# Vacant expert slots left out of the row gathers of a mixture-of-experts stage, on eight cores

## The chip, the cores and the metric

The kernel runs on the 8 cores of one Trainium2 chip. Cores 0 to 3 (die 0) take the first batch, cores 4 to 7 (die 1) the second. No core waits for another: each computes the first layer for all 1024 tokens of its batch and the second for its own 256 queries. The metric is the device time of the slowest core in microseconds (us).

## What is computed

Two layers, each x + s * silu(g), with s a kind of attention and g a feed-forward network of the layer-normed x. The change touches the feed-forward network of the first layer, a mixture of 32 experts of which each token takes 6:

```python
idx, w = _route(xf, Wr, br)                 # 6 of 32 experts for each token
gate = jnp.zeros((T, E), w.dtype).at[jnp.arange(T)[:, None], idx].add(w)
def step(acc, ew):
    w1, w2, g = ew
    h = jnp.square(jax.nn.relu(xf @ w1.T)) @ w2.T
    return (acc + g[:, None] * h, None)
acc, _ = jax.lax.scan(step, jnp.zeros_like(xf), (W1, W2, gate.T))
shared = jnp.square(jax.nn.relu(hidden_tensor @ Ws1.T)) @ Ws2.T
return shared + moe_out
```

A core has T = 1024 tokens of 512 numbers, E = 32 experts with 256 hidden units, K = 6 choices a token. Linear attention over chunks, then the second layer (softmax attention, a ternary feed-forward network) follow.

## The kernel before

`route_and_shared` computes the router's scores, picks the experts and gives each choice a slot. Expert e owns a block of BS = 256 slots, two tiles of P = 128 (BT = 2), so slot 256 e + i belongs to the i-th token, in the core's order, that chose e. The slots of a block are filled from the first on. Choices beyond the 256th would go to 23 further blocks (MORE), computed by a second call of `experts` behind a branch on their count. A matmul of one-hot matrices (L413) makes the list of tokens: for each slot the token's number, times one, summed. A slot that nobody took gets the sum of nothing, 0, the number of token 0. The list lies in PSUM, 128 partitions by 110 tiles, and L526 copies it as whole numbers into `m_tokens`.

`experts` then runs the 32 blocks as a pipeline over all engines. For block i:

- SP loads the 1 MB of the expert's weights into a ring of three stages, `m_ex_stage` (L608). The load for block i + 5 stands in SP's program ahead of the store of block i.
- GpSimd (POOL) gathers the token rows by the list, one indirect DMA of 128 rows for each half of a block (L642), out of `rows_scratch` in DRAM. A row is 2 KB: the high and low float16 halves of 512 numbers. `ex_xg` is a ring of eight tiles, so a gather waits until the tile of four blocks earlier has been transposed (semaphore `turned`).
- TensorE (PE) transposes the two tiles (L780), multiplies by the first weights (24 matmuls of 256 columns: each product is three matmuls of high and low halves, helper `split_product`, L59 to L61), then by the second (12 matmuls of 512 columns).
- ScalarE (ACT) and VectorE (DVE) split the weights into high and low halves (L663, L719), copy the transposes out of PSUM (`ex_xT`, L669 and L726), apply relu and square, split again, and copy a half of the result each into `ex_y` (L689, L741).
- SP stores `ex_y`, 512 KB, to `y_scratch` (L618). `ex_y` has two buffers, so the copy for block i waits until the store of block i - 2 has landed.

The order of each engine's work is the order in which the functions are written. ACT does, for block i: the weight split of i + 2, the transposes' copy of i + 2, relu and square of i + 1, and then the result of i. While it stands at a result it can't do the copy of the next transposes, and PE, whose next transposes need that PSUM bank, stands as well. In the odd blocks 1 to 9 ACT and DVE also split the weights of the linear attention (`side_high`, `side_low`).

Behind the experts each token's six result rows are gathered from `y_scratch` in `linear_attention` (L943, 48 gathers of 128 rows of 2 KB); slots that nobody took are never read. Loads and stores of SP go through one DMA queue (q1), POOL's gathers through another (q0), and both through the same 16 DMA engines.

Of the kernel before, what the change touches and what calls it, by code (L numbers as in the profile page):

```python
# [10 lines left out]
ALU = mybir.AluOpType  # L11
# [3 lines left out]
P = 128  # L15
BATCH, T, D = 2, 1024, 512
# [5 lines left out]
NJ = T // P  # L22
EPS = 1e-5

E, M = 32, 256
# [13 lines left out]
BT = BS // P  # L39
MORE = K * T // (BS + 1)  # L40
NB_ALL = E + MORE
SLOTS = E * BS
TILES = NB_ALL * BS // P

F = 2048
SCALE_ROUTE = 2.5
# [176 lines left out]
def route_and_shared(nc, m):  # L223
# [4 lines left out]
    with ctx:  # L228
        sb = lambda name, shape, dt=F32: ctx.enter_context(nc.sbuf_tensor("rt_" + name, shape, dt))
# [26 lines left out]
        low = sb("low", [P, NJ, K], F16)  # L256
        onehot_high = sb("onehot_high", [P, NJ, K, TILES], F16)
        onehot_low = sb("onehot_low", [P, NJ, K, P], F16)
# [6 lines left out]
        token = m.kept.token  # L265
# [4 lines left out]
        square = sb("square", [P, SHARED, MC * BS])  # L270
        hh = sb("hh", [P, 2, SHARED, MC * BS], F16)
        hl = sb("hl", [P, 2, SHARED, MC * BS], F16)
        loaded, tables_loaded, split = sem("loaded"), sem("tables_loaded"), sem("split")
        logits_done, step, sig = sem("logits_done"), sem("step"), sem("sig")
        masked, placed, paired, listed = sem("masked"), sem("placed"), sem("paired"), sem("listed")
# [3 lines left out]
        LOGIT, PLACE, UP, DOWN = 0, 1, 2, 6  # L279
# [75 lines left out]
        def _(pe):  # L355
# [54 lines left out]
            for j in range(NJ):  # L410
                pe.wait_ge(paired, j + 1)
                for k in range(K):
                    mm = pe.matmul(m.bank[:, LOGIT, 0:TILES], onehot_low[:, j, k, :], onehot_high[:, j, k, :],  # L413
                                   start=(j == 0 and k == 0), stop=(j == NJ - 1 and k == K - 1))
# [3 lines left out]
        def _(dve):  # L418
            n = [0]

            def then(ins):

                n[0] += 1
                ins.then_inc(step, 1)
                dve.wait_ge(step, n[0])
# [91 lines left out]
            for j in range(NJ):  # L517
                dve.tensor_tensor(onehot_low[:, j], iota[:, :].unsqueeze(1).broadcast_to([P, K, P]),
                                  low[:, j, :].unsqueeze(2).broadcast_to([P, K, P]), ALU.is_equal)
                then(dve.tensor_tensor(onehot_high[:, j], iota[:, 0:TILES].unsqueeze(1).broadcast_to([P, K, TILES]),  # L520
                                       high[:, j, :].unsqueeze(2).broadcast_to([P, K, TILES]), ALU.is_equal))
                dve.tensor_scalar(onehot_high[:, j], onehot_high[:, j], token[:, j:j + 1], None,
                                  ALU.mult).then_inc(paired, 1)

            dve.wait_ge(listed, 1)
            dve.tensor_copy(m.tokens[:, :], m.bank[:, LOGIT, 0:TILES])  # L526


def finish_routing(dve, m):


    k = m.kept
    n = [0]

    def then(ins):
        n[0] += 1
        ins.then_inc(k.step, 1)
        dve.wait_ge(k.step, n[0])

    then(dve.tensor_tensor(k.owner[:, :, :], k.upto[:, :].unsqueeze(1).broadcast_to([P, MORE, E]),  # L540
                           k.number[:, :].unsqueeze(2).broadcast_to([P, MORE, E]), ALU.is_le))
    then(dve.tensor_reduce(k.owners[:, :], k.owner[:, :, :], AX.X, ALU.add))
    then(dve.tensor_scalar(k.owners[:, :], k.owners[:, :], float(E - 1), float(P), ALU.min, ALU.mult))
    dve.tensor_scalar(m.more_rows[:, :], k.owners[:, :], k.token[:, 0:1], None, ALU.add)
    dve.tensor_copy(m.more_count[:, :], k.upto[:, E - 1:E])
    then(dve.tensor_tensor(k.same[:, :, :, :], k.slot[:, :, :].unsqueeze(2).broadcast_to([P, NJ, K, E]),
                           k.top[:, :, 0:K].unsqueeze(3).broadcast_to([P, NJ, K, E]), ALU.is_equal))
    then(dve.tensor_tensor(k.same[:, :, :, :], k.same[:, :, :, :],
                           k.gate[:, :, :].unsqueeze(2).broadcast_to([P, NJ, K, E]), ALU.mult))
    then(dve.tensor_reduce(k.gates[:, :, :], k.same[:, :, :, :], AX.X, ALU.add))  # L550

    dve.tensor_scalar(m.slots[:, :, :], k.top[:, :, 0:K], float(SLOTS), -1.0, ALU.min, ALU.add)
    then(dve.scalar_tensor_tensor(m.gates[:, :, :], k.top[:, :, 0:K], float(SLOTS), k.gates[:, :, :], ALU.is_le,
                                  ALU.mult))
    dve.tensor_tensor(m.more_gates[:, :, :], k.gates[:, :, :], m.gates[:, :, :], ALU.subtract)
    dve.tensor_scalar(m.more_slots[:, :, :], k.top[:, :, 0:K], float(SLOTS + 1), float(-SLOTS - 1), ALU.max,
                      ALU.add)


def experts(nc, m, tag, blocks, further):  # L560
# [4 lines left out]
    with ctx:  # L565
        sb = lambda name, shape, dt=F32: ctx.enter_context(nc.sbuf_tensor(f"{tag}_{name}", shape, dt))
        sem = lambda name: m.sem(f"{tag}_{name}")
        n = len(blocks)
        AHEAD, WR, SR = 4, 3, m.ex_ring
        EARLIER = 2  # L570
        XR = AHEAD * BT
        stage = m.ex_stage
# [50 lines left out]
        @block.gpsimd  # L623
        def _(pool):
            weights = m.d["WE"].rearrange("e p w -> (e p) w")

            def gather_weights(i):
                if i >= SR:
                    pool.wait_ge(w_hi, i - SR + 1)
                    pool.wait_ge(w_lo, i - SR + 1)  # L630
                b = blocks[i] - E
                pool.indirect_dma_start(stage[:, i % SR, :], None, weights,
                                        bass.IndirectOffsetOnAxis(ap=m.more_rows[:, b:b + 1], axis=0)
                                        ).then_inc(staged[i % SR], 16)

            def gather(i):
                for half in range(BT):
                    t = i * BT + half
                    if t >= XR:
                        pool.wait_ge(turned, t - XR + 1)  # L640
                    at = blocks[i] * BT + half
                    pool.indirect_dma_start(xg[:, t % XR, :], None, m.rows_dram,  # L642
                                            bass.IndirectOffsetOnAxis(ap=m.tokens[:, at:at + 1], axis=0)
                                            ).then_inc(gathered[t % XR], 16)

            if further:
                for i in range(SR):
                    gather_weights(i)
            for i in range(AHEAD):
                gather(i)  # L650
            for i in range(n):
                if further and i + SR < n:
                    gather_weights(i + SR)
                if i + AHEAD < n:
                    gather(i + AHEAD)
# [60 lines left out]
        def _(dve):  # L716
# [33 lines left out]
            if not further:  # L750
                finish_routing(dve, m)
# [1102 lines left out]
def program(nc, d, out):  # L1854
# [3 lines left out]
    with ExitStack() as ctx:  # L1858
        def sb(name, shape, dt=F32, on=ctx):
            return on.enter_context(nc.sbuf_tensor("m_" + name, shape, dt))  # L1860
# [30 lines left out]
        with ExitStack() as first:  # L1891
# [8 lines left out]
            m.more_gates = sb("more_gates", [P, NJ, K], F32, first)  # L1900
            m.tokens = sb("tokens", [P, TILES], U32, first)
            m.more_rows = sb("more_rows", [P, MORE], U32, first)
# [88 lines left out]
def constants(part):  # L1991

    f, h = np.float32, np.float16
    c = {"ident": np.eye(P, dtype=f), "ident16": np.eye(P, dtype=h)}
    c["tri"] = np.triu(np.ones((P, P), h), 1)
    c["ones"] = np.ones((P, P), h)
    every = lambda row, dt=f: np.broadcast_to(np.asarray(row, dt), (P,) + np.shape(row))
    c["iota"] = every(np.arange(P), h)
    c["earlier"] = every(np.tril(np.ones((E, E)), -1))
    c["first_slot"] = every(np.arange(E) * BS)  # L2000
    c["to_more"] = every(E * BS - BS - np.arange(E) * BS)
    c["token"] = np.arange(T).reshape(NJ, P).T.astype(f)
    c["number"] = every(np.arange(MORE))
    c["block_mask"] = np.kron(np.eye(HG, dtype=f), np.ones((DK, DK), f))
    tokens = order(part)
    t = tokens.astype(f)[:, None]
    inv = (f(1.0) / f(10000.0) ** (np.arange(HALF, dtype=f) / f(HALF))).astype(f)
    ang = (t * inv[None, :]).astype(f)
    cos, sin = np.cos(ang).astype(f), np.sin(ang).astype(f)
    c["cos0"] = cos.reshape(NB, P, HALF).transpose(1, 0, 2)  # L2010
    c["sin0"] = np.stack([-sin, sin], 1).reshape(NB, P, 2, HALF).transpose(1, 0, 2, 3)
    inv = (f(1.0) / f(10000.0) ** (np.arange(0, HD, 2, dtype=f) / f(HD))).astype(f)
    ang = (t * inv[None, :]).astype(f)
    scale = f(QS / (XS * WS))
    c["cos1"] = np.tile((np.cos(ang).astype(f) * scale).T, (P // HH, 1))
    c["sin1"] = np.tile((np.sin(ang).astype(f) * scale).T, (P // HH, 1))

    queries = tokens[:P].reshape(P // CHUNK, CHUNK)[:, :OWN].reshape(QT)
    hidden = tokens[None, :P] > np.tile(queries, REP)[:, None]
    far = np.zeros((P, 3, P), h)  # L2020
    far[:, 0] = np.eye(P) * FAR
    far[:, 1] = np.where(hidden, -FAR, 0)
    far[:, 2] = far[:, 1].T
    c["far"] = far
    c["zeros"] = np.zeros(H1 * QN, h)
    c["units"] = np.full(HKV * T, QS, h)
    return c
# [49 lines left out]
```

## Time and profile before

| | us |
|---|---|
| median of 3 runs of the kernel before | 778.54 |
| lowest and highest of them | 773.75, 798.13 |
| the profiled execution, whole | 777.54 |
| its span, first to last instruction, slowest core (core 0) | 775.6 |
| the spans of all eight cores | 756.3 to 775.6 |

The profiled execution's own time is 1.9 us longer than the span of its slowest core. TensorE's granted clock is given as a share of the full 2.4 GHz; the other level is 1.2 GHz, so that 0.75 is a stretch spent half at either.

### The profile page before, as it was taken

Reading aid. Unit: us, or ns where it says so; the run is one execution under the profiler, and the core shown is the slowest. Engines: PE = TensorE matmul, PEld = TensorE weight load, DVE = VectorE, ACT = ScalarE, POOL = GpSimd, SP = SyncE. Lnnn points to the kernel's source line nnn. Section 1 sums busy time; section 2 is a strip of 40 time slices with the busy share of each in tenths; the row PEclk is TensorE's granted clock in tenths of the full one; section 3 lists DMA queues with packets and bytes.
Section 4 is the critical chain, followed back from the end, with each engine's and each line's share of the span. In section 5 each row is a group of like instructions: output and inputs, shape, how many; then the busy total and the mean of one; then the engine's idle time right before and its main releaser. Section 6 shows DMA issues by size and latency. Waiting matters only on the chain. (4 is left out here: it accounts for less than half of the span.)

```text
span 775.6 us, 11454 instructions; the slowest of 8 cores (756.3 to 775.6 us)
## 1 busy us (share of the span) xinstructions
PE 595.1 (77%) x4397; PEld 365.6 (47%) x4397; DVE 505.6 (65%) x741; ACT 339.8 (44%) x448; POOL 271.7 (35%) x223
## 2 busy tenths in 40 slices
PE   0589588695969899995999989886168071878996
PEld 0466365573747666661445545444046041443443
DVE  5599765785847575750217888886489584886433
ACT  1523344774646565640223445556250140225673
POOL 1245462232322222004303898896335730110000
PEclk9999879798979988886888999998559595999999
DMA  7592289898989999715501444443196166010000
GB/s 234 167 308 96 77 206 233 267 253 242 280 242 308 279 288 279 245 60 130 213 1 54 136 136 139 146 140 119 41 323 215 45 69 86 1 56 2 3 2 30
DMA packets 46445, 119.30 MB, mean 154 GB/s; under 512 B 7184, under 2 KB 10896, under 8 KB 42000
## 3 DMA queue, kind: packets, MB, share of 16 engines
q1 hardware_dynamic: 37424, 89.12, 37.3%
q0 software_dynamic: 8960, 29.37, 15.7%
q8 instruction: 38, 0.62, 0.3%
q14 instruction: 23, 0.19, 0.1%
HBM read 97.46 MB, written 20.48 MB: 152 GB/s over the span
## 5 line engine op out<-in xcount | busy, mean ns | idle before, releaser
L642 POOL DMA_INDIRECT ex_xg<-rows_scratch,m_tokens x64 | 72.5, 1133 | 156.2 <-PE bank L780 134.8
L719 DVE SCALAR_TENSOR_TENSOR ex_wl<-m_ex_stage,ex_wh 128x2048 f16<-128x2048 f32 x32 | 73.2, 2289 | 21.5 <-ACT ex_wh L663 20.7
L59 PE MATMUL bank<-ex_xT,ex_wh 128*128 128x256 f16 x256 | 75.9, 297 | 2.0 <-issue 2.0
L60 PE MATMUL bank<-ex_xT,ex_wh 128*128 128x256 f16 x256 | 75.8, 296 | 0.0
L61 PE MATMUL bank<-ex_xT,ex_wl 128*128 128x256 f16 x256 | 75.5, 295 | 0.0
L780 PE MATMUL bank<-m_ident,ex_xg 128*128 128x128 f16 x512 | 39.4, 238 | 40.1 <-ACT ex_xT L669 29.6
L943 POOL DMA_INDIRECT la_parts<-y_scratch,m_slots x48 | 60.0, 1250 | 14.0 <-issue 13.5
L663 ACT ACTIVATE ex_wh<-m_ex_stage 128x2048 f16<-128x2048 f32 x32 | 60.9, 1902 | 2.4 <-PEq L228 2.4
L780 PEld LDWEIGHTS bank<-m_ident,ex_xg 128*128 128x128 f16 x512 | 35.5, 107 | 49.5 <-issue 34.7
L689 ACT ACTIVATE ex_y<-bank 128x512 f32<-128x512 f32 x32 | 19.0, 594 | 87.2 <-DMA y_scratch<-ex_y 56.7
L1623 DVE TENSOR_REDUCE m_mx<-bank 128x1 f32<-128x512 f32 (+2 forms) x96 | 48.0, 551 | 14.0 <-PE bank L1725 10.8
L741 DVE TENSOR_SCALAR ex_y<-bank 128x512 f32<-128x512 f32 x32 | 22.0, 688 | 50.8 <-DMA y_scratch<-ex_y 37.2
L59 PE MATMUL bank<-ex_wh,ex_hh 128*128 128x512 f16 x128 | 51.0, 399 | 0.6 <-DVE ex_hl L735 0.6
L61 PE MATMUL bank<-ex_wh,ex_hl 128*128 128x512 f16 x128 | 51.0, 399 | 0.0
L60 PE MATMUL bank<-ex_wl,ex_hh 128*128 128x512 f16 x128 | 51.0, 399 | 0.0
L1600 ACT ACTIVATE m_stage<-bank 128x1024 f32<-128x1024 f32 (+3 forms) x64 | 40.9, 649 | 20.8 <-PE bank L1744 13.5
L59 PE MATMUL bank<-m_la_parts,m_xhl 128*128 128x512 f16 x96 | 39.6, 413 | 9.5 <-issue 9.5
L953 POOL TENSOR_TENSOR la_t<-la_a,la_sin 128x512 f32<-128x512 f32 x16 | 27.0, 1707 | 46.4 <-DVE la_a L1053 46.4
L60 PE MATMUL bank<-m_la_parts,m_xhl 128*128 128x512 f16 x96 | 39.4, 410 | 0.0
L61 PE MATMUL bank<-m_la_parts,m_xhl 128*128 128x512 f16 x96 | 39.3, 410 | 0.0
L669 ACT ACTIVATE ex_xT<-bank 128x1024 f16<-128x1024 f16 x32 | 32.5, 1015 | 14.1 <-PE bank L780 14.1
L1118 DVE SCALAR_TENSOR_TENSOR m_acc<-la_parts,m_gates,m_acc 128x512 f32<-128x512 f32 x48 | 37.0, 771 | 1.4
(282 smaller groups left out, 1513.3 us busy)
## 6 DMA issues: line engine op xcount, KB each, us to landing
m_ex_stage<-in_WE SPq DMA_DIRECT2D x34, 1024.0 KB
y_scratch<-ex_y SPq DMA_DIRECT2D x32, 512.0 KB
la_side<-in_w1T SPq DMA_DIRECT2D x8, 512.0 KB, 7.0
la_side<-in_w2T SPq DMA_DIRECT2D x8, 512.0 KB, 6.2
m_stage<-in_w1T SPq DMA_DIRECT2D x4, 1024.0 KB, 14.2
m_stage<-in_w2T SPq DMA_DIRECT2D x4, 1024.0 KB, 16.0
m_x<-in_x SPq DMA_DIRECT2D x8, 256.0 KB, 5.7
rows_scratch<-ln_xt SPq DMA_DIRECT2D x8, 256.0 KB, 2.2
```

Of the source, the lines that this page charges most:

```text
L59: pe.matmul(out, w_hi, x_hi, start=start, stop=False, **kw)
L60: pe.matmul(out, w_hi, x_lo, start=False, stop=False, **kw)
L61: return pe.matmul(out, w_lo, x_hi, start=False, stop=stop, **kw)
L642: pool.indirect_dma_start(xg[:, t % XR, :], None, m.rows_dram, bass.IndirectOffsetOnAxis(ap=m.tokens[:, at:at + 1], axis=0)).then_inc(gath ...
L663: act.activation(wh[:, i % WR, :], stage[:, i % SR, :], ACT.Copy, scale=WS).then_inc(w_hi, 1)
L669: act.activation(*turned_tile(i, 0), ACT.Copy).then_inc(evacuated[0], 1)
L719: dve.scalar_tensor_tensor(wl[:, i % WR, :], stage[:, i % SR, :], WS, wh[:, i % WR, :], ALU.mult, ALU.subtract).then_inc(w_lo, 1)
L780: mm = pe.transpose(to[:, a, c, :], xg[:, t % XR, at:at + P], m.ident16[:, :])
L943: pool.indirect_dma_start(parts[:, j % 2 * K + k, :], None, m.y_dram, bass.IndirectOffsetOnAxis(ap=m.slots[:, j, k:k + 1], axis=0)).then_i ...
L1118: dve.scalar_tensor_tensor(m.acc[:, j, :], parts[:, j % 2 * K + k, :], m.gates[:, j, k:k + 1], m.acc[:, j, :], ALU.mult, ALU.add).then_inc ...
L1600: act.activation(pexp[:, u % 2, :, 0:n].rearrange("p (s h) n -> p s h n", s=2), m.bank[:, at:at + 2, 0:2 * n].rearrange("p s (h n) -> p s ...
L1623: dve.tensor_reduce(to, m.bank[:, max_bank(u), 0:n], AX.X, ALU.max).then_inc(max_done, 1)
```

## The change

The list now holds the token's number plus one (the constant `token` counts from 1), so that 0 means a vacant slot and nothing else. From the list the index is made in four instructions where one stood: for the first AHEAD = 4 blocks (8 tiles) and for the further blocks it is max(list, 1) - 1, which is token 0 for a vacant slot as before. For the tiles 8 to 63, blocks 5 to 32, it is list - 1 + 2048 where the list is 0, and list - 1 elsewhere. A vacant slot thus has the index 2047, beyond the last token, 1023. Every gather of `experts` in its first call has a bound of 1023 and the order to leave out what lies beyond it without an error. The tile keeps what it held in those rows, the rows of a token that an earlier block gathered, and their results are never read. The row index for further blocks' weights subtracts the one again in the instruction that adds the token's number.

```diff
+AHEAD = 4
+FIRST_TILES = AHEAD * BT
...
+        vacant = sb("vacant", [P, E * BT - FIRST_TILES])
...
             dve.wait_ge(listed, 1)
-            dve.tensor_copy(m.tokens[:, :], m.bank[:, LOGIT, 0:TILES])
+            listing = m.bank[:, LOGIT, 0:TILES]
+            then(dve.tensor_scalar(vacant[:, :], listing[:, FIRST_TILES:E * BT], 0.0, 2.0 * T, ALU.is_equal, ALU.mult))
+            for tiles in (slice(0, FIRST_TILES), slice(E * BT, TILES)):
+                dve.tensor_scalar(m.tokens[:, tiles], listing[:, tiles], 1.0, -1.0, ALU.max, ALU.add)
+            dve.scalar_tensor_tensor(m.tokens[:, FIRST_TILES:E * BT], listing[:, FIRST_TILES:E * BT], -1.0, vacant[:, :],
+                                     ALU.add, ALU.add)
...
-    dve.tensor_scalar(m.more_rows[:, :], k.owners[:, :], k.token[:, 0:1], None, ALU.add)
+    dve.tensor_scalar(m.more_rows[:, :], k.owners[:, :], k.token[:, 0:1], -1.0, ALU.add, ALU.add)
...
+                    bound = {} if further else dict(bounds_check=T - 1, oob_is_err=False)
                     pool.indirect_dma_start(xg[:, t % XR, :], None, m.rows_dram,
-                                            bass.IndirectOffsetOnAxis(ap=m.tokens[:, at:at + 1], axis=0)
+                                            bass.IndirectOffsetOnAxis(ap=m.tokens[:, at:at + 1], axis=0), **bound
                                             ).then_inc(gathered[t % XR], 16)
...
-    c["token"] = np.arange(T).reshape(NJ, P).T.astype(f)
+    c["token"] = np.arange(1, T + 1).reshape(NJ, P).T.astype(f)
```

`then` adds a semaphore wait of VectorE on its own instruction. No instruction changes its place on any engine. On VectorE, between the one-hot matrices of the list and the first weight split of the experts, the kernel before has:

```order
101 L522 TENSOR_SCALAR rt_onehot_high<-rt_onehot_high,m_kept_token 128x660
102 L526 CAST m_tokens<-bank 128x110
103 L228 UNCONDITIONAL_BRANCH
104 L715 UNCONDITIONAL_BRANCH
105 L719 SCALAR_TENSOR_TENSOR ex_wl<-m_ex_stage,ex_wh 128x2048
```

At the same place the changed kernel has (`bank` is the list in PSUM, `rt_vacant` the new tile):

```order
101 L525 TENSOR_SCALAR rt_onehot_high<-rt_onehot_high,m_kept_token 128x660
102 L530 TENSOR_SCALAR rt_vacant<-bank 128x56
103 L532 TENSOR_SCALAR m_tokens<-bank 128x8
104 L532 TENSOR_SCALAR m_tokens<-bank 128x46
105 L533 SCALAR_TENSOR_TENSOR m_tokens<-bank,rt_vacant 128x56
106 L230 UNCONDITIONAL_BRANCH
107 L724 UNCONDITIONAL_BRANCH
108 L728 SCALAR_TENSOR_TENSOR ex_wl<-m_ex_stage,ex_wh 128x2048
```

Three instructions more stand ahead of the end of the routing stage, and with it ahead of the first gather; everything behind has the order it had.

## Rows read from the trace of the kernel before

**Rows 1.** Spans and granted clock of the cores, and of the two dies.

```profile
core 0: 775.6 us, clock 0.868
...
core 2: 756.3 us, clock 0.907
...
die 0 (median of its cores): 769.7 us, clock 0.881
die 1 (median of its cores): 771.6 us, clock 0.893
```

**Rows 2.** Stretches of core 0 (columns as in the first line).

```profile
core 0: us, PE busy (x) PEld busy (x) DVE busy (x) ACT busy (x) POOL busy (x), PEclk, DMA share, GB/s
...
140.00:180.00 40.00, 36.53 (x300) 26.57 (x300) 34.06 (x31) 30.42 (x32) 13.82 (x12) 0.92 0.96 266
180.00:220.00 40.00, 32.84 (x261) 23.48 (x262) 26.20 (x26) 24.03 (x26) 10.72 (x10) 0.91 0.91 264
220.00:260.00 40.00, 33.41 (x262) 23.78 (x260) 24.36 (x25) 22.34 (x25) 10.18 (x10) 0.87 0.93 275
260.00:300.00 40.00, 36.48 (x263) 25.07 (x262) 24.37 (x25) 22.46 (x25) 9.91 (x10) 0.84 0.96 283
300.00:320.00 20.00, 18.67 (x127) 11.75 (x126) 15.04 (x16) 13.90 (x17) 2.22 (x2) 0.81 0.87 289
320.00:340.00 20.00, 20.00 (x143) 13.64 (x141) 14.15 (x15) 13.10 (x15) 0.00 (x0) 0.81 0.34 126
```

**Rows 3.** Waits of core 0 from 140 to 320 us, longest in total first.

```profile
engine line waited for: us in total, times, longest us
POOL ex_xg L642 <- PE bank L780: 125.0, 22, 14.3
ACT ex_y L689 <- DMA y_scratch<-ex_y: 42.6, 10, 10.4
...
PE bank L780 <- ACT ex_xT L669: 28.8, 6, 10.2
DVE ex_y L741 <- DMA y_scratch<-ex_y: 26.9, 9, 7.4
```

**Rows 4.** Instructions of ACT on core 0 in order of time: results of blocks.

```profile
198.19 0.60 ACT L689 ACTIVATE ex_y<-bank 128x512 f32<-128x512 f32 x1 [1.12 <-PE bank L61]
...
204.30 0.60 ACT L689 ACTIVATE ex_y<-bank 128x512 f32<-128x512 f32 x1 [1.33 <-PE bank L61]
...
212.38 0.60 ACT L689 ACTIVATE ex_y<-bank 128x512 f32<-128x512 f32 x1 [3.24 <-DMA y_scratch<-ex_y]
...
225.87 0.60 ACT L689 ACTIVATE ex_y<-bank 128x512 f32<-128x512 f32 x1 [9.03 <-DMA y_scratch<-ex_y]
```

**Rows 5.** The line of ACT's results on core 0: durations, first and last start.

```profile
L689 ACT ACTIVATE ex_y<-bank x32: 577/597/598, 113.8 to 351.0; 128x512 f32<-128x512 f32 x32
```

**Rows 6.** DMA issues: line engine op xcount, KB each.

```profile
m_ex_stage<-in_WE SPq DMA_DIRECT2D x34, 1024.0 KB
y_scratch<-ex_y SPq DMA_DIRECT2D x32, 512.0 KB
...
ex_xg<-rows_scratch,m_tokens POOLq DMA_INDIRECT x64
...
la_parts<-y_scratch,m_slots POOLq DMA_INDIRECT x48
```

**Rows 7.** The line of ACT's results on core 2.

```profile
L689 ACT ACTIVATE ex_y<-bank x32: 577/597/598, 111.7 to 337.8; 128x512 f32<-128x512 f32 x32
```

**Rows 8.** The page's DMA queues: packets, MB, share of 16 engines' span.

```profile
q1 hardware_dynamic: 37424, 89.12, 37.3%
q0 software_dynamic: 8960, 29.37, 15.7%
```

**Rows 9.** A stretch of core 2, columns as in rows 2.

```profile
300.00:320.00 20.00, 18.56 (x158) 13.11 (x155) 14.25 (x15) 13.09 (x15) 0.58 (x1) 1.00 0.92 286
```

**Rows 10.** DVE's instructions on core 0 around the list and in the routing's rest.

```profile
86.74 0.27 DVE L526 CAST m_tokens<-bank 128x110 uint32<-128x110 f32 x1 [1.75 <-PE bank L413]
...
93.36 0.25 DVE L543 TENSOR_SCALAR m_kept_owners<-m_kept_owners 128x23 f32<-128x23 f32 x1
93.64 0.24 DVE L544 TENSOR_SCALAR m_more_rows<-m_kept_owners,m_kept_token 128x23 uint32<-128x23 f32 x1
...
99.22 0.25 DVE L552 TENSOR_SCALAR m_slots<-m_kept_top 128x48 uint32<-128x48 f32 x1
99.32 0.20 DVE L553 SCALAR_TENSOR_TENSOR m_gates<-m_kept_top,m_kept_gates 128x48 f32<-128x48 f32 x1
```

**Rows 11.** POOL's instructions on core 0: the first gathers, in order of time.

```profile
88.03 1.12 POOL L642 DMA_INDIRECT ex_xg<-rows_scratch,m_tokens  x1 [9.15 <-POOLq L228]
89.46 2.90 POOL L642 DMA_INDIRECT ex_xg<-rows_scratch,m_tokens  x1 [0.30 <-issue]
92.66 0.94 POOL L642 DMA_INDIRECT ex_xg<-rows_scratch,m_tokens  x1 [0.30 <-issue]
```

More of the change, by code:

```diff
@@ L568, in experts @@
         n = len(blocks)
-        AHEAD, WR, SR = 4, 3, m.ex_ring
+        WR, SR = 3, m.ex_ring
         EARLIER = 2
```

## The prediction, made before the changed kernel ran

> **What bounds the kernel now.** I read the cores first: core 0 is the slowest and has the lowest clock of the two shown, 0.868 against 0.907 for core 2, which is 19 us faster [rows 1]. No core waits for another, so what the change does on core 0 is what counts, as long as core 0 or one like it stays the slowest.
>
> The change touches only the expert stage. The stretches of core 0 [rows 2] show two things busy together there: from 140 to 320 us the 16 DMA engines are 87 to 96% busy, and PE 82 to 93%. The waits tell which of the two ends last [rows 3]. ACT stands 42.6 us, in 10 waits, for the store of an earlier block's result before it may write `ex_y` again, DVE 26.9 us for the same stores. While ACT stands there it can't empty the PSUM bank of the next transposes, and PE waits 28.8 us for that, in 6 waits. POOL, which issues the gathers, waits 125.0 us for PE: it is far ahead and bounds nothing.
>
> ACT's instructions in order of time show the rhythm [rows 4]. Where results wait for PE alone, one follows the other after 204.30 - 198.19 = 6.1 us. Where they wait for a store, after 8.1 us (212.38) and 13.5 us (225.87). Over the stage the mean is (351.0 - 113.8) / 31 = 7.65 us a block [rows 5]. So PE could do a block in some 6.1 us at the clock of that moment, and the DMA engines stretch it to 7.65 in bursts: the DMA side falls behind, a store comes late, and PE stops.
>
> The traffic of a block is 1024 KB of weights, 512 KB of results [rows 6] and two gathers of 128 rows of 2 KB, 524 KB more or a quarter: 2.10 MB in all. At the 264 to 289 GB/s of these stretches [rows 2] that is 7.3 to 7.9 us, which is the mean of a block again.
>
> PE has its share in core 0's time, though. Core 2 has the same traffic and starts its results 2.1 us earlier, but ends them 13.2 us earlier, at 337.8 us [rows 5, 7]. About 11 us of core 0's expert stage is therefore PE's clock and not DMA. In core 0's stretches the clock sinks from 0.92 to 0.81, and from 320 us on PE is busy without a gap while DMA is at 0.34 [rows 2].
>
> **What the change removes.** Each core has 64 gathers of 128 slots, 8192 slots, for 6 x 1024 = 6144 choices. The further blocks weren't run: the trace has 64 gathers to `ex_xg`, 34 weight loads (32 experts and two shared) and no gather of weights [rows 6]. So all choices have a slot in the 32 blocks and exactly 2048 slots, a quarter, are vacant. I take them as evenly spread over the experts, 64 in each block of 256. The 56 gathers from the fifth block on then leave out 56 x 32 = 1792 rows, the rows of 14 gathers, 3.67 MB.
>
> What these are worth in DMA time, in two ways:
> - By bytes, at the 271 GB/s that is about the mean of the stretches from 140 to 320 us: 3.67 MB / 271 = 13.5 us.
> - By the time of their queue: q0 took 15.7% of 775.6 us for 64 + 48 = 112 gathers, 1.09 us each of all 16 engines together [rows 6, 8]. 14 of them are 15.2 us. Per MB, q0 costs 121.8 / 29.37 = 4.1 us and q1 289.3 / 89.12 = 3.2 us, so a gathered byte is dearer than a loaded one; at q1's price the 3.67 MB would be 11.9 us.
>
> I take 13.5 us of DMA time; 11.9 and 15.2 are kept for the range.
>
> How much of it reaches the end? At most PE's wait for the stores, 28.8 us, can go. The savings come evenly, 0.48 us a block from the fifth on. Up to 260 us two thirds of the saving fall, 9 us, and PE's idle time in these 120 us is 120 - (36.53 + 32.84 + 33.41) = 17.2 us [rows 2]: that converts fully. The last third, 4.5 us, meets a core 0 that idles only 60 - (36.48 + 18.67) = 4.9 us from 260 to 320; I count half, 2.2 us. That makes 11 us. Against it stands the clock. With less idle time before them PE's products may be granted less, as in core 0's own later, denser stretches, where PE is 93 to 100% busy at 0.81 [rows 2]. The bounds are none given back, 0, and all of it, 11. The nearest rows are a pair: from 180 to 220 us PE is 82% busy at 0.91, from 260 to 300 us 91% busy at 0.84. Busy times clock is 0.75 and 0.77, nearly the same. Core 2 speaks against it: from 300 to 320 us it is 93% busy at 1.00 [rows 9]. I take a quarter given back, 2.7 us, for core 0. The gain is some 8.3 us.
>
> Nothing behind the stage takes the gain back by waiting, as far as the code goes: `linear_attention` starts behind the experts' last instruction on every engine, and its loads go out then.
>
> **What the change adds.** On VectorE four instructions stand for one, on the path: the list's matmul, the index, the first gather, the first transposes. The cast took 0.27 us [rows 10]. The first new one has a wait behind it; such a pair took 93.64 - 93.36 = 0.28 us. The others are issued without waits, about 0.10 us apart (99.22 to 99.32), with some 0.2 us to the last one's end. The sum is 0.28 + 0.2 + 0.2 = 0.7, less 0.27: 0.4 us more. Nothing hides it. Its bounds are 0.1 and 1.0 us, if each had its full duration of 0.25. The `- 1` in `more_rows` rides in an instruction that is there.
>
> On POOL each gather now compares an index with a bound. No row shows a gather with a bound. One without takes 0.94 us in most cases and 2.90 at most, with 0.30 between them [rows 11]. From below, leaving out descriptors could save some of the 0.94. From above, I take the 2.90: two gathers a block are then 6.4 us, still under the 7.65 of a block, and POOL waits for PE for 125.0 us anyway [rows 3]. So I take 0 on the path. What hides it is that wait, and the four blocks by which the gathers run ahead.
>
> **Sum.** -11.0 + 2.7 + 0.4 = -7.9 us on the profiled execution: 777.5 - 7.9 = 769.6. The median of the runs shown, 778.54, is 1.0 us above the profiled one, so the forecast is 770.5.
>
> **Rivals.**
>
> *A. The saving is worth more (chance 0.17).* Every vacant slot reads the same 2 KB, token 0. If many engines on one address are slow, the rows left out are the dear ones. For it: q0's 4.1 us per MB against q1's 3.2 [rows 8]. Against it: q0's price holds also for the 48 gathers that have no vacant slot, and scattered rows of 2 KB explain it as well. If the vacant rows cost half as much again, 15.2 x 1.5 = 23 us of DMA time go, and PE's 28.8 us of waiting can take up most of them: a gain of 16 to 20 us, 758 to 763.
>
> *B. The slowest DMA engines lose nothing (0.26).* The vacant slots are the last of each block. At 192 choices they are the slots 192 to 255, the partitions 64 to 127 of the second gather; the first gather has none. If an engine always serves the same partitions, those with the low ones carry all their rows as before and the others lose half. A transfer is done when its last engine is, and the weights and stores that PE waits for run over all 16. What is left is relief from shared traffic, between nothing and the 8 us of above. I take 2 us, less 0.4: 777. A core that PE's clock holds, as core 0 from 320 us on, looks the same from outside, as does a bound that is checked but saves no transfer. For it: vacant slots are packed together by construction. Against it: no view here splits the DMA engines.
> The Trainium skill, page "DMA: Bandwidth & Descriptors", section "The descriptor swizzle", says how a transfer to 128 partitions from GpSimd is dealt out: engines 0 to 7 write partitions 0 to 63 and engines 8 to 15 partitions 64 to 127. By that rule the rival holds, unless a gather is dealt out otherwise; no row here shows it.
>
> *C. Slower: the bound makes a gather dear on POOL (0.07).* If comparing 128 indices and leaving rows out is done one at a time, the issue grows. It decides from half a block on, 7.65 / 2 = 3.8 us for a gather with its pause. At 4.6 us the 28 blocks take 28 x (9.2 - 7.65) = 43 us more: 821. For it: issues of 2.90 us occur without a bound [rows 11]. Against it: even these leave it hidden.
>
> The stage moves about 275 GB/s while its engines are over 90% busy [rows 2]: engines that hold on to each packet longer, not a full memory. The Trainium skill, page "HBM Reference", section "Specifications (TRN2)", gives a core some 358 GB/s when both of a pair stream. The trace stays below that; by it memory wouldn't be the limit and engine time, 15.2 us, would be the better price than bytes, 13.5: 1 to 2 us more gain.
>
> **How the numbers follow.** Forecast 0.50 (gains of 4 to 13 us, 765 to 775), A 0.17, B 0.26, C 0.07. A measurement of this kernel tells about 2%, 15.6 us, from no change. Faster by that is A, and a sliver of the forecast: 0.18. Slower is C: 0.07. The rest, 0.75, is within. The range from 760 to 780 takes in the forecast with its bounds, B, and half of A; C and the best of A are left out.
>
> **What would show each step.** The page's q0 should move 29.37 - 3.67 = 25.7 MB; if it is unchanged, the rows were not left out. L689 should wait some 10 us less for its stores in core 0 and PE less for `ex_xT`, and the last result should start 5 to 12 us before 351.0. If q0's bytes fall and the waits don't, B is right. If PE's waits go and the stage keeps its length, look at the granted clock. Gathers of 3.8 us on POOL, and PE waiting for `ex_xg`, would be C. The first gather should start some 0.4 us later than 88.03. The forecast is wrong if the stage is more than 13 us or less than 4 us shorter.

## The result and the profile after

The changed kernel is faster: its time is 0.939 of that before, 95% interval 0.929 to 0.948. Two of its four runs (773.5 and 778.6 us) show one die slower at a lower clock than the other and are left out of the ratio; the other two took 726.3 and 730.4 us. The profiled execution took 726.3 us, 51.2 less than the profiled one before. The spans of its eight cores are 715.4 to 724.5 us.

The DMA queues on the page of the changed kernel (core 5, its slowest), as in [rows 8]:

```profile
q1 hardware_dynamic: 37424, 89.12, 40.4%
q0 software_dynamic: 8960, 25.63, 11.9%
```

The bytes went as counted: 29.37 - 25.63 = 3.74 MB, 1826 rows, against 1792 estimated. The queue's time went by more. It was 121.8 us and is 11.9% of 724.5 = 86.2 us, so 35.6 us are gone where I had 15.2. Core against core it is 32 to 42 us. The time of q1's packets stayed: 289.3 us before, 292.7 here.

Stretches of core 0 of the changed kernel, as in [rows 2]:

```profile
core 0: us, PE busy (x) PEld busy (x) DVE busy (x) ACT busy (x) POOL busy (x), PEclk, DMA share, GB/s
140.00:180.00 40.00, 40.00 (x341) 28.56 (x340) 38.49 (x37) 33.78 (x37) 12.79 (x13) 1.00 0.99 317
180.00:220.00 40.00, 40.00 (x342) 29.17 (x340) 32.88 (x34) 30.37 (x34) 27.33 (x14) 1.00 0.99 323
220.00:260.00 40.00, 40.00 (x344) 28.84 (x343) 32.81 (x35) 29.27 (x33) 26.33 (x14) 1.00 1.00 325
```

Fewer rows are gathered, and yet more bytes move in a microsecond, 317 to 325 GB/s for 264 to 275 in the same stretches before. PE has no gap, and its granted clock is 1.00 for 0.87 to 0.92. The waits of core 0 from 140 to 320 us, as in [rows 3] (the last one is the linear attention's):

```profile
POOL ex_xg L651 <- PE bank L789: 47.8, 20, 3.8
...
ACT ex_y L698 <- PE bank L63: 32.6, 24, 2.0
ACT la_gT L1034 <- PE bank L63: 21.6, 1, 21.6
```

ACT's waits for the stores, 42.6 us, and PE's for the transposes' copy, 28.8 us, are not among them any more: ACT now waits for PE. On core 5, the slowest here, ACT still waits 20.6 us for stores between 100 and 320 us, in 11 short waits, but PE only 1.4 us for the copy. The results of core 0, one after the other, and their line as in [rows 5]:

```profile
154.87 0.58 ACT L698 ACTIVATE ex_y<-bank 128x512 f32<-128x512 f32 x1
...
160.91 0.60 ACT L698 ACTIVATE ex_y<-bank 128x512 f32<-128x512 f32 x1 [1.33 <-PE bank L63]
...
167.08 0.58 ACT L698 ACTIVATE ex_y<-bank 128x512 f32<-128x512 f32 x1
```

```profile
L698 ACT ACTIVATE ex_y<-bank x32: 579/597/599, 111.9 to 296.9; 128x512 f32<-128x512 f32 x32
```

From first to last result it is 185.0 us for 237.2, or 5.97 us a block for 7.65. The 14336 columns that PE multiplies in a block (24 x 256, 12 x 512, 16 x 128) would take 5.97 us at one a cycle of 2.4 GHz, an estimate that meets the measured rhythm. On core 0 the expert stage is now bound by PE at its full clock.

Where the 52.2 us went is read from the whole stage in one stretch, first to last result: cores 0 and 2 before, then cores 0 and 2 of the changed kernel (columns as above).

```profile
113.80:351.00 237.20, 206.94 (x1552) 142.69 (x1549) 155.89 (x158) 140.68 (x156) 53.38 (x50) 0.88 0.85 247
111.70:337.80 226.10, 195.74 (x1556) 136.46 (x1553) 154.34 (x155) 139.89 (x154) 56.10 (x50) 0.95 0.88 258
...
111.90:296.90 185.00, 184.90 (x1555) 132.45 (x1552) 156.29 (x157) 142.03 (x156) 82.53 (x50) 1.00 0.91 297
113.60:300.40 186.80, 185.08 (x1556) 132.38 (x1553) 154.59 (x156) 141.28 (x155) 66.33 (x50) 1.00 0.90 293
```

On core 0 PE's idle time fell from 30.3 to 0.1 us, and its busy time, for the same products, from 206.9 to 184.9, because the granted clock rose. On core 2 it is 28.6 us of idle time and 10.7 of busy time. The 11 us of busy time that core 0 had more than core 2 before lie mostly behind 275 us, where stalls don't explain them. From there on core 0 was granted a steady 0.81 to the end of the stage, whether PE had gaps or not, core 1 nearly so, and no other core. By an estimate, 76 us at 0.81 instead of 1.00 are some 14 us. First core 0, then core 1, then a stretch of core 0 with a gap:

```profile
274.90:300.00 25.10, 25.10 (x181) 17.34 (x179) 15.26 (x16) 12.64 (x14) 7.28 (x8) 0.81 0.99 275
...
274.90:300.00 25.10, 24.89 (x183) 17.18 (x181) 14.78 (x15) 13.09 (x15) 7.82 (x8) 0.81 0.95 276
...
300.00:310.00 10.00, 8.67 (x57) 5.31 (x56) 6.23 (x8) 6.92 (x8) 2.22 (x2) 0.81 0.84 284
```

What held the two cores there isn't shown; the changed kernel's stage has no such stretch. On the six other cores the stage shortened by 39 to 49 us, 45 in the mean: 34 of idle time, close to the 32 to 42 us that q0 gave back, and 12 of busy time.

The index cost what was counted. On core 0 it takes 0.66 us on VectorE from its first instruction's start to the last one's end, 0.4 more than the cast [rows 10]. A gather holds POOL 1.00 us at the median for 0.94 [rows 11], but on cores 0, 2, 4 and 6 many take 3.1 us (the mean is 1.4 to 1.7 us, on the other four 1.1 to 1.2, and before 1.1 to 1.2 on all). On core 0 it is every second one from 180 us on, and why isn't shown. POOL still waits 47.8 us for PE, so this stayed hidden.

```profile
85.29 0.22 DVE L530 TENSOR_SCALAR rt_vacant<-bank 128x56 f32<-128x56 f32 x1 [0.57 <-PE bank L416]
85.54 0.28 DVE L532 TENSOR_SCALAR m_tokens<-bank 128x8 uint32<-128x8 f32 x2
85.74 0.21 DVE L533 SCALAR_TENSOR_TENSOR m_tokens<-bank,rt_vacant 128x56 uint32<-128x56 f32 x1
```

```profile
L651 POOL DMA_INDIRECT ex_xg<-rows_scratch,m_tokens x64: 996/1002/3112, 87.0 to 261.0; - x64
...
241.44 1.00 POOL L651 DMA_INDIRECT ex_xg<-rows_scratch,m_tokens  x1 [1.69 <-PE bank L789]
242.74 3.11 POOL L651 DMA_INDIRECT ex_xg<-rows_scratch,m_tokens  x1 [0.30 <-issue]
```

### The profile page after: what moved, and what is told of

It is laid out like the page before. It is cut to its first block and busy times, and to the rows that moved or that the text cites. A ratio compares the mean times of both kernels' runs of the same rounds, so it can differ in the third digit from the quotient of the medians.

```text
span 724.5 us, 11521 instructions; the slowest of 8 cores (715.4 to 724.5 us)
## 1 busy us (share of the span) xinstructions
PE 566.8 (78%) x4397; PEld 353.6 (49%) x4397; DVE 506.3 (70%) x744; ACT 340.0 (47%) x448; POOL 274.0 (38%) x223
## 3 DMA queue, kind: packets, MB, share of 16 engines
q0 software_dynamic: 8960, 25.63, 11.9%
## 5 line engine op out<-in xcount | busy, mean ns | idle before, releaser
L651 POOL DMA_INDIRECT ex_xg<-rows_scratch,m_tokens x64 | 75.0, 1172 | 114.2 <-PE bank L789 94.0
L61 PE MATMUL bank<-ex_xT,ex_wh 128*128 128x256 f16 x256 | 70.9, 277 | 1.3 <-issue 0.8
L63 PE MATMUL bank<-ex_xT,ex_wl 128*128 128x256 f16 x256 | 70.9, 277 | 0.0
L62 PE MATMUL bank<-ex_xT,ex_wh 128*128 128x256 f16 x256 | 70.9, 277 | 0.0
L1609 ACT ACTIVATE m_stage<-bank 128x1024 f32<-128x1024 f32 (+3 forms) x64 | 41.0, 650 | 20.8 <-PE bank L1753 13.5
L61 PE MATMUL bank<-ex_wh,ex_hh 128*128 128x512 f16 x128 | 48.5, 379 | 0.4 <-DVE ex_hl L744 0.4
L62 PE MATMUL bank<-ex_wl,ex_hh 128*128 128x512 f16 x128 | 48.5, 379 | 0.0
L63 PE MATMUL bank<-ex_wh,ex_hl 128*128 128x512 f16 x128 | 48.5, 379 | 0.0
L789 PE MATMUL bank<-m_ident,ex_xg 128*128 128x128 f16 x512 | 35.2, 223 | 13.1 <-DMA ex_xg<-rows_scratch,m_tokens 11.6
L61 PE MATMUL bank<-m_la_parts,m_xhl 128*128 128x512 f16 x96 | 37.7, 393 | 9.5 <-POOL la_v L980 9.5
L789 PEld LDWEIGHTS bank<-m_ident,ex_xg 128*128 128x128 f16 x512 | 32.2, 100 | 20.8 <-DMA ex_xg<-rows_scratch,m_tokens 12.0
L62 PE MATMUL bank<-m_la_parts,m_xhl 128*128 128x512 f16 x96 | 37.4, 390 | 0.0
L63 PE MATMUL bank<-m_la_parts,m_xhl 128*128 128x512 f16 x96 | 37.1, 387 | 0.0
L221 PE MATMUL bank<-m_ident,ln_xt 128*128 128x128 f16 x128 | 15.4, 310 | 27.6 <-POOL ln_xt L202 25.5
```

The lines of the kernel that those rows point to most:

```text
L61: pe.matmul(out, w_hi, x_hi, start=start, stop=False, **kw)
L62: pe.matmul(out, w_hi, x_lo, start=False, stop=False, **kw)
L63: return pe.matmul(out, w_lo, x_hi, start=False, stop=stop, **kw)
L789: mm = pe.transpose(to[:, a, c, :], xg[:, t % XR, at:at + P], m.ident16[:, :])
L1609: act.activation(pexp[:, u % 2, :, 0:n].rearrange("p (s h) n -> p s h n", s=2), m.bank[:, at:at + 2, 0:2 * n].rearrange("p s (h n) -> p s ...
```

## The experiments

Two theories came out of that. "One address", rival A made larger: reads of one 2 KB row by many at once are slow and hold up everything on the DMA engines. "Bytes": a sixteenth less traffic was enough to tip the stage from DMA to PE, and the clock did the rest. Ratios are to the kernel before, run beside each.

**Spread rows, no bound** separates them: no byte less, and no common address.

```diff
-            then(dve.tensor_scalar(vacant[:, :], listing[:, FIRST_TILES:E * BT], 0.0, 2.0 * T, ALU.is_equal, ALU.mult))
+            then(dve.scalar_tensor_tensor(vacant[:, :], listing[:, FIRST_TILES:E * BT], 0.0,
+                                          token[:, 0:1].broadcast_to([P, E * BT - FIRST_TILES]), ALU.is_equal, ALU.mult))
...
-                    bound = {} if further else dict(bounds_check=T - 1, oob_is_err=False)
+                    bound = {}
```

> The changed kernel with every row gathered again and no bound, but from the fifth block on a vacant slot of partition p reads row p of the core's tokens instead of token 0. It moves as many bytes as the kernel before (q0 29.4 MB). Theory 'one address' (the vacant slots were dear because they all read the same 2 KB): most of the gain stays, ratio to before 0.94 to 0.96, stage some 190 us from first to last result, GB/s near 320. Theory 'bytes' (a sixteenth less traffic tips the stage from DMA to PE, and TensorE's clock then recovers): as before, ratio 0.99 to 1.01, stage 230 to 237 us.

Measured: 0.950 (0.942 to 0.957), 39 us less than before with all the bytes. The queues of its slowest core, 2, and stretches of its core 0:

```profile
q1 hardware_dynamic: 37424, 89.12, 39.0%
q0 software_dynamic: 8960, 29.37, 14.2%
```

```profile
140.00:180.00 40.00, 39.40 (x338) 28.15 (x337) 36.85 (x35) 32.23 (x36) 15.22 (x13) 1.00 1.00 327
180.00:220.00 40.00, 38.00 (x306) 26.71 (x304) 29.76 (x32) 26.36 (x30) 11.92 (x12) 0.96 0.99 311
```

The bytes are those of before and the rate is that of the changed kernel. q0 takes 14.2% of 735.9 = 104.5 us, 17 less than before for the same rows. Some waits for stores are left (ACT on core 0: 31.2 us, none longer than 5.3), so DMA is still close to the bound here. "Bytes" alone is out.

**Bound with row 0** asks whether the bound itself helps: the factor `2.0 * T` is `1.0`, so that a vacant slot's index is 0.

> The changed kernel with its bound on every gather and its index instructions, but a vacant slot's index is 0 again, within the bound, so no row is left out. 'One address' and 'bytes' both: as before, ratio 0.99 to 1.01, q0 29.4 MB. A third theory, that a gather with a bound is dealt out or paced in a better way, whatever it leaves out: ratio 0.94 to 0.96.

Measured: 0.993 (0.990 to 0.997). Nearly as before: core 0 waits for the stores again and is granted 0.89 to 0.93.

**Bound with row 1023**, the same with `float(T)`: not row 0, but still one row.

> As the one with the bound and row 0, but the vacant slots of the fifth block on read row 1023, the last within the bound. 'One address': as before, ratio 0.99 to 1.01, whichever row it is. If row 0 is special (by its place in DRAM, or because the first blocks' vacant slots read it too), it is faster, by up to the whole 6%.

Measured: 0.990 (0.988 to 0.993). It is not row 0 as such. Why these two are 0.7 and 1.0% below 1 I don't know.

**Weights less, on the kernel before**, takes 3.67 MB away elsewhere:

```diff
-                sp.dma_start(stage[:, i % SR, :], m.d["WE"][blocks[i]]).then_inc(staged[i % SR], 16)
+                cols = WE if further or i < AHEAD else WE * 7 // 8
+                sp.dma_start(stage[:, i % SR, 0:cols], m.d["WE"][blocks[i]][:, 0:cols]).then_inc(staged[i % SR], 16)
```

> The kernel before, token 0 in all vacant slots, but from the fifth block on a weight load brings seven eighths of its columns (the last eighth keeps what an earlier expert left there, so that part of the result is another). 28 x 131 KB = 3.67 MB less, the same bytes that the change takes off the gathers. 'Bytes': nearly the changed kernel's time, ratio 0.94 to 0.95. 'One address': only what I had forecast for the bytes, 6 to 13 us, ratio 0.983 to 0.992, and the stores are still waited for.

Measured: 0.984 (0.978 to 0.990), 12 us less. That is what as many bytes are worth where DMA bounds; core 0 still waits for the stores. It fits the other pair: from spread rows, 0.950, to left out, 0.939, is 1.1%, some 8 us (the intervals overlap).

**Half.** Rows are left out in blocks 5 to 18 only (tiles 8 to 35); from there on vacant slots read token 0 again.

```diff
-            then(dve.tensor_scalar(vacant[:, :], listing[:, FIRST_TILES:E * BT], 0.0, 2.0 * T, ALU.is_equal, ALU.mult))
+            vacancies = lambda a, b, index: dve.tensor_scalar(
+                vacant[:, a - FIRST_TILES:b - FIRST_TILES], listing[:, a:b], 0.0, index, ALU.is_equal, ALU.mult)
+            vacancies(FIRST_TILES, 36, 2.0 * T)
+            then(vacancies(36, E * BT, 1.0))
```

> The changed kernel, but rows are left out only in blocks 5 to 18 (tiles 8 to 35); in blocks 19 to 32 a vacant slot reads token 0 again. 'One address', with the clock following the stalls: half of the gain, ratio 0.965 to 0.975, and in one trace the first half of the stage with PE busy throughout at 1.00 and some 320 GB/s, the second with 264 to 290 GB/s, waits for the stores and a lower granted clock. If the gain were a matter of the stage's start (a debt of transfers worked off early), nearly all of it stays: 0.94 to 0.95.

Measured: 0.969 (0.965 to 0.973), half. Core 0 shows both regimes in one execution:

```profile
140.00:180.00 40.00, 40.00 (x342) 28.55 (x340) 38.49 (x36) 33.78 (x37) 12.68 (x13) 1.00 0.98 315
180.00:200.00 20.00, 20.00 (x174) 14.78 (x172) 14.79 (x16) 12.71 (x14) 13.45 (x8) 1.00 1.01 292
200.00:220.00 20.00, 10.76 (x82) 6.96 (x80) 8.05 (x8) 8.71 (x10) 3.25 (x3) 0.90 0.88 234
220.00:260.00 40.00, 35.13 (x281) 25.10 (x279) 26.14 (x29) 22.68 (x27) 14.47 (x12) 0.93 0.90 275
```

From 140 to 200 us PE is busy without a gap at 1.00. From 200 us on the same program, with token 0 back in the gathers, has PE busy for 10.76 of 20 us, less data on the move, and a clock of 0.90. Within this execution the clock is lower where the stalls are.

How long PE is idle in all doesn't decide the clock by itself. Core 0 of the two-row version below, the first of its stretches, beside the same stretch of core 0 before [rows 2]:

```profile
140.00:180.00 40.00, 36.36 (x307) 25.47 (x306) 33.83 (x31) 29.02 (x31) 16.90 (x12) 1.00 0.97 299
```

Both have PE busy for some 36.4 of 40 us, at 1.00 here and at 0.92 before. PE's waits for the transposes' copy are 3.1 us at most on this core, and up to 10.2 us before.

**Eight rows and two rows**, on spread rows: partition p reads row p mod 8, or p mod 2 (`7` or `1` in the one line that matters).

```diff
+            then(dve.tensor_copy(few_i[:, :], token[:, 0:1]))
+            then(dve.tensor_scalar(few_i[:, :], few_i[:, :], 7, None, ALU.bitwise_and))
+            then(dve.tensor_scalar(few[:, :], few_i[:, :], 1.0, None, ALU.add))
...
+                                          few[:, 0:1].broadcast_to([P, E * BT - FIRST_TILES]), ALU.is_equal, ALU.mult))
```

> As the kernel in which vacant slots read spread rows, without a bound, but they read only eight rows, partition p row p mod 8; some 64 vacant slots of a gather then share eight addresses of 2 KB. If the cost lies in many readers of one row, most of the gain of spreading stays: 0.95 to 0.965. If a few rows close together are as bad (one bank or channel of the memory), as before: 0.98 to 1.0.

> As the kernel with eight rows, with two: partition p reads row p mod 2. Some 64 vacant slots of a gather share two addresses of 2 KB. If the cost falls with the number of readers of one row at a time, this lies between one row (0.99) and eight (0.95): 0.96 to 0.98. If it needs exactly one row, it is as eight rows, 0.95.

Measured: eight rows 0.952 (0.948 to 0.957), two rows 0.968 (0.965 to 0.971). With one row at 1.00 (the kernel before) and up to 64 at 0.950, two rows already bring two thirds of that gain and eight nearly all. So the cost is in many readers of one row, not in the closeness of a few rows.

**All slots of 14 blocks read row 0**, the rest as in the changed kernel, for the price of one such read:

```diff
-            dve.scalar_tensor_tensor(m.tokens[:, FIRST_TILES:E * BT], listing[:, FIRST_TILES:E * BT], -1.0, vacant[:, :],
-                                     ALU.add, ALU.add)
+            dve.tensor_scalar(m.tokens[:, FIRST_TILES:36], listing[:, FIRST_TILES:36], 0.0, None, ALU.mult)
+            dve.scalar_tensor_tensor(m.tokens[:, 36:E * BT], listing[:, 36:E * BT], -1.0,
+                                     vacant[:, 36 - FIRST_TILES:], ALU.add, ALU.add)
```

> The changed kernel, but in blocks 5 to 18 all 256 slots read token 0, taken ones too (the results of these 14 experts are others). Blocks 19 to 32 leave the vacant rows out. 14 x 256 = 3584 reads of one row against 1792 in the kernel before. If such reads are worked off one after another, whichever DMA engine asks, their cost follows their number: before, 1792 of them cost about 39 us (one row against spread rows), 22 ns each; here 78 us, less what PE and the other transfers hide: ratio to before 1.00 to 1.05. If it is the DMA engines of partitions 64 to 127 that are late, each of them has 16 such reads a block for 14 blocks, as many as 8 a block for 28: ratio 0.97 to 0.99.

Measured: 1.039 (1.036 to 1.042). The results of core 0 in those blocks, the first and last of ten:

```profile
156.18 0.60 ACT L699 ACTIVATE ex_y<-bank 128x512 f32<-128x512 f32 x1 [29.83 <-DMA y_scratch<-ex_y]
...
261.90 0.60 ACT L699 ACTIVATE ex_y<-bank 128x512 f32<-128x512 f32 x1 [6.99 <-DMA y_scratch<-ex_y]
```

A block takes (261.90 - 156.18) / 9 = 11.75 us, 5.8 more than PE's 5.97. Over the whole, (1.039 - 0.939) x 775.4 = 77 us for 3584 reads, 22 ns each, or 20 without some 4 us for the 1.9 MB that aren't left out there. In the kernel before, spreading 1792 such reads saved 39 us, 22 ns each. In time of the kernel, twice the reads cost about twice as much. The queues of core 0 say more:

```profile
q1 hardware_dynamic: 37424, 89.12, 35.2%
q0 software_dynamic: 8960, 27.67, 21.2%
```

q1's packets took 35.2% of 799.4 = 281.4 us, no longer than the 289.3 before: loads and stores aren't slower themselves beside such reads, they come later. It is q0's packets that take longer, 169.5 us here. An estimate from these shares on all eight cores, less the ordinary price of the rows in the spread version: a read of row 0 costs q0's packets 12 to 21 ns here, 17 in the mean, averaged over the 16 engines; at 64 a block it was 8 to 14 ns, 11 in the mean. So the equal 22 ns of kernel time hide different prices in the queue, and aren't the time that the memory needs for a read. The forecast for late engines of the upper partitions, 0.97 to 0.99, took a read to cost an engine the same at 64 and at 256 a block. As q0's packets say that it doesn't, this run leaves open whether half of the engines stood behind row 0 in the kernel before.

**The changed kernel with weights less** asks what bounds it now.

> The changed kernel with weight loads of seven eighths of the columns from the fifth block on, 3.67 MB less again (that part of the result is another). If the changed kernel's stage is now held by PE at its full clock, 5.97 us a block, this gives nothing: ratio to before 0.935 to 0.942. If DMA still bounds it, another 6 to 11 us: 0.925 to 0.932.

Measured: 0.934 (0.930 to 0.938), just under my window and within the interval of the changed kernel. Another 3.67 MB give about 4 us, with intervals that overlap, where before they gave 12. The queue is hardly the bound any more.

**First blocks spread too**: in the first four blocks, which can't leave rows out, vacant slots of partition p read row p.

> The changed kernel, and in the first four blocks, which still gather every row, a vacant slot of partition p reads row p instead of token 0. If one address is what costs, the first eight gathers, and the weight loads beside them, get quicker too: 1 to 4 us less than the changed kernel, ratio to before 0.932 to 0.938. If the first blocks are held by something else (their gathers' issue on GpSimd), no difference to the changed kernel, 0.939.

Measured: 0.939 (0.935 to 0.942), no difference to the changed kernel. Their vacant slots, some 4 x 64, are too few, or PE has no use for the DMA time there; it doesn't say which. No version tried beats the changed kernel by more than the intervals.

## Why the prediction was wrong

The direction and the place were right: the expert stage, the stores that ACT waits for, 3.7 MB of q0, 0.4 us for the index, a gather with a bound that stays hidden. The size was wrong by a factor of six: 0.061 x 776.7 = 47 us by the ratio, for 8, and the range ended at 760.

**The step that failed is the price of the rows left out.** "I take 13.5 us of DMA time" counts them like any other. As many bytes do cost about that: 12 us (weights less) and 8 us (spread to left out). But a vacant row was no row like the others, since all read token 0. That alone was 39 us of the kernel's time. Rival A had the mechanism and a chance of 0.17, but priced it at half as much again as a common row, 23 us. q0's packets gave back 32 to 42 us, 36 on core 0, while q1's stayed as they were. I had read 4.1 against 3.2 us per MB as scattered rows, because the 48 gathers without vacant slots have the same queue. The row mixed both kinds of gather, and no view had parted them. What should have weighed more is that the engines were 91 to 96% busy at 264 to 283 GB/s, busy and slow at once. I had put that down to engines that hold on to each packet longer, and the question why they do was left there.

**The overlap was sized too small as well.** I let 11 of 13.5 us reach the end and capped it by PE's wait for the stores, 28.8 us. The waits did go, and no more than they: PE's idle time on core 0 fell by 30 us. But work between the waits got quicker too, which the cap forgot. (PE's idle time from 140 to 320 us adds up to 22 us in [rows 2]; the 28.8 take in a wait that began before 140.)

**The clock had the wrong sign.** I let a quarter of the gain, 2.7 us, be given back by a lower clock in denser work. In its place the same products took PE 22 us less on core 0 and 9 to 15 less on the six cores that weren't held at 0.81. The forecast rested on core 0's clock sinking from 0.92 to 0.81 as its work grew denser. Its last part was the steady 0.81 from 275 us on, which comes with gaps and without, and which lies in the later one of the pair of stretches, 0.84. Core 2's row, 93% busy at 1.00 [rows 9], was the one to follow. The Trainium skill, page "TensorE: Matmul & The Clock Gate", section "Part 1: The HAM clock gate (the "warmup" mystery)", has an idle array fall to the lower clock and a busy one reach the full one. The half experiment agrees, 1.00 without gaps and 0.90 to 0.93 with them. The stretch from 320 to 340 us before, 20.00 of 20 us busy at 0.81 [rows 2], doesn't fit it, and I have no run that explains it.

**Rival B**, that the slowest DMA engines lose nothing, did not come as forecast: leaving the rows out is worth 8 us more than spreading them, not far from the 12 us of bytes spread over all partitions. By the rule in the Trainium skill, page "DMA: Bandwidth & Descriptors", section "The descriptor swizzle", the upper partitions belong to engines 8 to 15. No view shows the engines one by one, so how a gather is dealt out stays open. **Rival C** did not come either. The gathers did hold POOL longer, a mean of up to 1.7 us and 3.1 at most, where I had taken 2.90 as the worst, but it stayed hidden.

## What to carry to other kernels

A padding index that points all vacant slots at one row makes a queue behind that row; let them read different rows if they can't be left out, which here gave 39 of some 47 us. When a queue is busy and its GB/s are below what the same profile shows elsewhere, ask what its transfers have in common before pricing them by bytes. In a stage where transfers make TensorE pause, look at the clock as a second gain of removing the pause, here 9 to 15 us beside some 34, and leave out stretches in which it is low with and without pauses.

## What the runs showed of the hardware

Reads of one 2 KB row of DRAM by 128-row gathers cost 20 to 22 ns of kernel time each beyond an ordinary read, at 64 and at 256 such reads a block, on all eight cores, each with its own row. With eight rows the cost is nearly gone (0.952 for 0.950). The gathers' own packets take longer, by an estimate 11 ns a read at 64 a block and 17 at 256 in the mean of the cores, averaged over the 16 engines; the packets of loads and stores don't (281 to 295 us with 3584 such reads, 286 to 292 before). A gather with a bound moves none of the bytes of the rows left out, though the queue's packet count stays 8960. Whether the queue forms in the memory, at its controller or on the way was not tried.
